# Routing of the experts written out with batched moments, and the state-space scan over both channel chunks in one run

## The edit

Routing: the loop of the device is gone and all 8 groups are written out. The moments are taken in three batches, of 1, 3 and 4 groups; GpSimd raises a whole batch to the power and multiplies mean and inverse root into a shift. Normalising moves from VectorE to ScalarE (scale and shift), as do the copies of the logits and of the order; the second copy of the transposed group is dropped. The row buffers grow from 2 to 6, and logits, exponentials, order and the transposed group get two buffers each. The largest logit is taken from the list of the largest 8 rather than by a reduction of its own, the exponential subtracts it through its bias, and the denominator is summed over the 8 exponentials of that list. Scan: the two chunks of 512 become one scan over 1024 elements. Where the second chunk begins, its decay is 0, so that nothing of the first chunk runs on; from the second span on ScalarE computes the decay of that one element by itself and adds decay times carried value to the input. The cut diff (removed lines only where they help):

```diff
@@ -986,34 +986,37 @@
     G = 4
     N = TILES // G
     HT = TILES // 2
+    RING = 6
+    BATCHES = ((0,), (1, 2, 3), (4, 5, 6, 7))
...
-        rows = m.sb("rows", [P, 2, G, ROW])
-        xnT = m.sb("xnT", [P, DC, GROUP])
...
+        rows = m.sb("rows", [P, RING, G, ROW])
+        lg = m.sb("lg", [P, 2, G, EXPERTS])
+        top = m.sb("top", [P, 2, G, TOP])
+        top_less = m.sb("top_less", [P, 2, G, TOP])
+        top_ex = m.sb("top_ex", [P, 2, G, TOP])
+        neg = m.sb("neg", [P, 2, G])
...
+        pT = m.ps("pT", [P, 2, DC, BANK])
         pL = m.ps("pL", [P, 2, BANK])
+        pV = m.ps("pV", [P, 2, BANK])
...
         @block.gpsimd
         def _(pool):
             pool.memset(mhalf[:, :], -0.5).then_inc(consts, 1)
             pool.iota(ranki[:, :], [[-P, TILES]], base=TOK, channel_multiplier=-1).then_inc(consts, 1)
+            pool.wait_ge(consts, 2)
+            for b, of in enumerate(BATCHES):
+                at = slice(of[0] * G, (of[-1] + 1) * G)
+                pool.wait_ge(var_ready, b + 1)
+                pool.tensor_tensor(rstd[:, at], mom[:, 5, at], mhalf[:, at], ALU.pow).then_inc(rstd_ready, 1)
+                pool.wait_ge(rstd_ready, b + 1)
+                pool.tensor_tensor(shift[:, at], mom[:, 4, at], rstd[:, at], ALU.mult).then_inc(shift_ready, 1)
...
         @block.scalar
         def _(act):
+            def norm(n):
+                act.wait_ge(shift_ready, batch_of(n) + 1)
+                if n >= RING:
+                    act.wait_ge(stored[n % RING], 32 * (n // RING))
+                for q in range(G):
+                    k = n * G + q
+                    act.activation(rows[:, n % RING, q, 0:D], x_sb[:, tile_at(n, q), :], ACT.Identity,
+                                   scale=rstd[:, k:k + 1], bias=shift[:, k:k + 1]).then_inc(xn_ready, 1)
             def copy_xnT(n):
+                act.wait_ge(turned, n + 1)
+                act.activation(xnT_all[:, :, n * GROUP:(n + 1) * GROUP], pT[:, n % 2, :, :], ACT.Copy)\
+                   .then_inc(xnT_ready, 1)
+            def copy_logits(n):
+                act.wait_ge(logits, n + 1)
+                if n >= 2:
+                    act.wait_ge(val_ready, n - 1)
+                    act.wait_ge(exp_ready, n - 1)
+                act.activation(lg[:, n % 2, :, :].rearrange("p g e -> p (g e)"), pL[:, n % 2, 0:G * EXPERTS],
+                               ACT.Copy).then_inc(lg_ready, 1)
+            def exponentials(n):
+                act.wait_ge(less_ready, n + 1)
+                act.activation(top_ex[:, n % 2, :, :], top_less[:, n % 2, :, :], ACT.Exp).then_inc(top_exp, 1)
+                act.wait_ge(neg_ready, n + 1)
+                if n >= 2:
+                    act.wait_ge(weights, n - 1)
+                for q in range(G):
+                    e = act.activation(ex[:, n % 2, q, :], lg[:, n % 2, q, :], ACT.Exp, bias=neg[:, n % 2, q:q + 1])
+                e.then_inc(exp_ready, 1)
+            def keep_order(n):
+                act.wait_ge(val_turned, n + 1)
+                act.activation(order[:, n * 256:n * 256 + 256], pV[:, n % 2, 0:2 * P], ACT.Copy).then_inc(kept, 1)
+            norm(0)
+            norm(1)
+            for i in range(N + 2):
+                if i < N:
+                    copy_xnT(i)
+                if 1 <= i <= N:
+                    copy_logits(i - 1)
+                if i + 2 < N:
+                    norm(i + 2)
+                if 1 <= i <= N:
+                    exponentials(i - 1)
+                if i >= 2:
+                    keep_order(i - 2)
+            act.wait_ge(xnT_ready, N)
             act.wait_ge(kept, N)
...
         @block.vector
         def _(dve):
+            own = Chain(dve, dve_own)
+            def moments(b):
+                of = BATCHES[b]
+                at = slice(of[0] * G, (of[-1] + 1) * G)
+                for n in of:
+                    for q in range(G):
+                        own(dve.bn_stats(stats[:, n * G + q, :], x_sb[:, tile_at(n, q), :]))
+                own.settle()
+                own(dve.tensor_tensor(mom[:, 0, at], stats[:, at, 1], stats[:, at, 4], ALU.add))
+                own(dve.tensor_tensor(mom[:, 1, at], stats[:, at, 1], stats[:, at, 4], ALU.subtract))
+                own(dve.tensor_tensor(mom[:, 2, at], stats[:, at, 2], stats[:, at, 5], ALU.add))
+                own.settle()
+                own(dve.tensor_tensor(mom[:, 3, at], mom[:, 1, at], mom[:, 1, at], ALU.mult))
+                own(dve.tensor_scalar(mom[:, 4, at], mom[:, 0, at], -0.5, None, ALU.mult))
+                own(dve.tensor_scalar(mom[:, 2, at], mom[:, 2, at], 1.0 / D, LN_EPS, ALU.mult, ALU.add))
+                own.settle()
+                dve.scalar_tensor_tensor(out=mom[:, 5, at], in0=mom[:, 3, at], scalar=0.25, in1=mom[:, 2, at],
+                                         op0=ALU.mult, op1=ALU.add).then_inc(var_ready, 1)
+            def spread(a, n):
+                return a.rearrange("p (g a) -> p g a", a=1).to_broadcast([P, G, n])
+            def route(n):
+                s = n % 2
+                dve.wait_ge(lg_ready, n + 1)
+                if n >= 2:
+                    dve.wait_ge(exp_ready, n - 1)
+                for q in range(G):
+                    own(dve.max(top[:, s, q, :], lg[:, s, q, :]))
+                own.settle()
+                dve.tensor_tensor(top_less[:, s, :, :], top[:, s, :, :], top[:, s, :, 0:1].to_broadcast([P, G, TOP]),
+                                  ALU.subtract).then_inc(less_ready, 1)
+                dve.tensor_scalar(neg[:, s, :], top[:, s, :, 0], -1.0, None, ALU.mult).then_inc(neg_ready, 1)
+                for q in range(G):
+                    own(dve.match_replace(left[:, q, :], top[:, s, q, :], lg[:, s, q, :], NEG))
+                own.settle()
+                own(dve.tensor_tensor(mask[:, :, :], left[:, :, :], lg[:, s, :, :], ALU.not_equal))
+                dve.wait_ge(top_exp, n + 1)
+                own(dve.tensor_reduce(den[:, :], top_ex[:, s, :, :], AX.X, ALU.add))
+                own.settle()
+                if n >= 2:
+                    dve.wait_ge(val_turned, n - 1)
+                rk = rank[:, :].rearrange("p (h t) -> p h t", h=2)[:, :, n * 2:n * 2 + 2]
+                dve.tensor_tensor(val[:, s, :, :, :].rearrange("p t h e -> p h t e"),
+                                  mask[:, :, :].rearrange("p (h t) e -> p h t e", h=2),
+                                  rk.rearrange("p h (t a) -> p h t a", a=1).to_broadcast([P, 2, 2, EXPERTS]),
+                                  ALU.mult).then_inc(val_ready, 1)
+                own(dve.reciprocal(rden[:, :], den[:, :]))
+                dve.wait_ge(exp_ready, n + 1)
+                own(dve.tensor_tensor(exm[:, :, :], ex[:, s, :, :], mask[:, :, :], ALU.mult))
+                own.settle()
+                dve.tensor_tensor(rows[:, n % RING, :, D:ROW], exm[:, :, :], spread(rden[:, :], EXPERTS),
+                                  ALU.mult).then_inc(weights, 1)
+            moments(0)
             dve.wait_ge(consts, 2)
             dve.tensor_copy(rank[:, :], ranki[:, :]).then_inc(rank_ready, 1)
             dve.wait_ge(rw_turned, 1)
+            dve.tensor_copy(rwT[:, :, :], pT[:, 1, :, 0:EXPERTS]).then_inc(rwT_ready, 1)
+            moments(1)
...
+            for n in range(N):
+                route(n)
+                if n == 0:
+                    moments(2)
+            dve.wait_ge(val_ready, N)
             dve.wait_ge(weights, N)
...
+            def turn_group(n):
+                pe.wait_ge(xn_ready, n * G + G)
+                if n == 1:
+                    pe.wait_ge(rwT_ready, 1)
+                if n >= 2:
+                    pe.wait_ge(xnT_ready, n - 1)
...
+                        at = n * GROUP + q * P
+                        mm = pe.matmul(pL[:, n % 2, q * EXPERTS:(q + 1) * EXPERTS], xnT_all[:, c, at:at + P],
                                        rwT[:, c, :], start=(c == 0), stop=(c == DC - 1))
                 mm.then_inc(logits, 1)
...
+            turn_group(0)
+            pe.wait_ge(rwT_ready, 1)
+            for i in range(N + 2):
+                if i + 1 < N:
+                    turn_group(i + 1)
+                if i < N:
+                    logits_of(i)
+                if i >= 2:
+                    turn_order(i - 2)
...
-    B_RING, C_RING, H_RING, HC_RING, D_RING = 4, 2, 4, 3, 4
+    B_RING, C_RING, H_RING, HC_RING, D_RING = 4, 2, 4, 3, 2
...
+        first_decay = m.sb("first_decay", [P, 2])
         pC = m.ps("pC", [P, 2, BANK])
-        pD = m.ps("pD", [P, D_RING, BANK])
+        pD = m.ps("pD", [P, D_RING, DC, BANK])
...
         @block.scalar
         def _(act):
             act.wait_ge(consts, 1)
+            act.wait_ge(zeroed, D_RING)
             def decays(b, k):
                 n = k % STATES
+                act.wait_ge(h_ready, b * STEPS + (max(k - D_RING + 1, 0) + 1))
+                if k >= STATES:
+                    act.wait_ge(carried, b * KEPT + (max(k - STATES - 1, 0) + 1))
```

(143 more changed lines are left out.)

17 lines of the change are left out of this document (3 added, 14 removed).

## What the kernel has to compute

```python
# routing (runs twice): 64 experts, the 8 largest are kept
x = layernorm(x)
logits = x @ router_w.T
probs = softmax(logits)
topk_w, topk_ids = top_k(probs, 8)
topk_w = topk_w / sum(topk_w)
# each expert then takes its first 128 tokens
# state space (runs once): 256 channels x 16 states, along 2048 positions of 2 batches
x = layernorm(x)
A_bar = exp(delta[..., None] * A)
Bx = (delta * x)[..., None] * B_sel[:, :, None, :]
all_h = associative_scan(h[t] = A_bar[t] * h[t-1] + Bx[t])
y = sum(C_sel[:, :, None, :] * all_h, axis=-1) + D_param * x
```

## Baseline

| what | value |
|---|---|
| median of 3 runs | 3098.38 us (3093.67 to 3107.34) |
| the profiled execution: its own time | 3095.87 us |
| the profiled execution: span in the trace | 3094.0 us |
| VectorE, TensorE, ScalarE, GpSimd busy over the span | 2392.9, 2468.7, 1630.4, 1003.4 us |
| first routing, 1578 to 1671 us: VectorE, TensorE, ScalarE, GpSimd busy | 69.60, 48.97, 18.05, 8.10 us |
| second routing, 2619 to 2712 us: the same | 69.60, 48.97, 18.05, 8.07 us |
| granted TensorE clock in both routings | 0.50 |
| scan, 2181 to 2598 us: VectorE, GpSimd, TensorE, ScalarE busy | 406.50, 389.51, 278.69, 185.47 us |

### One profiled run, no edit

The page is one execution under the profiler, slowest core; times in us unless marked ns, Lnnn a source line. Parts: engine busy times, 40 slices in busy tenths (PEclk is TensorE's granted clock), DMA queues, the critical chain, the costliest instruction groups (busy, mean ns, idle before and its releaser), DMA issues. The chain is left out here.

```text
span 3094.0 us, 55311 instructions
## 1 busy us (share of the span) xinstructions
PE 2468.7 (80%) x14814; PEld 1125.1 (36%) x14814; DVE 2392.9 (77%) x4079; ACT 1630.4 (53%) x3174; POOL 1003.4 (32%) x758
## 2 busy tenths in 40 slices
PE   7698999999999999999766977736576766587773
PEld 4322333333322333332253566612122223546662
DVE  6798999999999999999168833338899998794333
ACT  3247788787877888788612322226444443222221
POOL 3400000000000000000201466652898995035672
PEclk9779999999999999999866999967899998589996
DMA  4414111111111111110523099770433331135997
GB/s 148 122 42 142 48 46 41 39 39 47 47 48 46 38 38 44 47 46 26 174 88 122 18 231 236 176 110 12 108 107 103 109 109 39 60 93 135 239 246 202
DMA packets 255280, 294.88 MB, mean 95 GB/s; under 512 B 39120, under 2 KB 210448, under 8 KB 254928
## 3 DMA queue, kind: packets, MB, share of 16 engines
q1 hardware_dynamic: 213280, 234.30, 25.8%
q0 software_dynamic: 33104, 46.42, 8.3%
q10 hardware_dynamic: 8544, 10.11, 1.1%
HBM read 223.35 MB, written 66.75 MB: 94 GB/s over the span
## 5 line engine op out<-in xcount | busy, mean ns | idle before, releaser
L732 DVE TENSOR_REDUCE att_mx<-att_pR 128x1 f32<-128x512 f32 x2048 | 1267.0, 683 | 75.0 <-PE att_pR L775 74.7
L713 ACT ACTIVATE att_probs<-att_pS 128x512 f32<-128x512 f32 x2048 | 1064.5, 602 | 261.0 <-PE att_pS L805 260.4
L805 PE MATMUL att_pS<-att_q,att_k 64*128 64x512 bf16 (+1 forms) x2048 | 705.2, 382 | 0.3 <-ACT att_probs L713 0.2
L822 PE MATMUL att_pA<-att_probs,att_vh 128*17 128x512 f32 x4096 | 544.5, 604 | 8.4 <-ACT att_acc_sb L694 8.0
L775 PE MATMUL att_pR<-att_ks,att_qs 64*128 64x512 bf16 x1024 | 402.8, 394 | 48.3 <-DMA att_k<-key_parts 27.1
L775 PE MATMUL att_pR<-att_k,att_q 64*128 64x512 bf16 x1024 | 402.3, 393 | 0.7 <-DVE att_mx L732 0.7
L805 PE MATMUL att_pS<-att_qs,att_ks 64*128 64x512 bf16 (+1 forms) x2048 | 399.3, 379 | 0.2
L2109 PE MATMUL sc_pY<-sc_hc,all_ident 128*128 128x512 f32 x512 | 264.9, 642 | 131.4 <-DVE sc_hc L2066 111.9
L1993 POOL TENSOR_TENSOR sc_bh<-ssm_du,sc_b 128x1024 f32<-128x1024 f32 x128 | 298.4, 2353 | 15.5 <-DVE sc_hc L2066 9.4
L775 PEld LDWEIGHTS att_pR<-att_ks,att_qs 64*128 64x128 bf16 x1024 | 95.6, 93 | 561.6 <-DVE att_mx L732 490.1
L657 POOL TENSOR_TENSOR att_neg<-att_mx,att_minus 128x16 f32<-128x16 f32 x32 | 7.1, 222 | 853.0 <-DVE att_mx L740 853.0
(11 more groups left out here) (291 smaller groups left out, 3502.8 us busy)
## 6 DMA issues: line engine op xcount, KB each, us to landing
sc_b<-scan_rows SPq DMA_DIRECT2D x128, 256.0 KB, 3.3
expert_sum<-att_zeros SPq DMA_DIRECT2D x4, 4224.0 KB, 21.7
att_qs<-query_parts SPq DMA_DIRECT2D x192, 64.0 KB, 2.2
att_q<-query_parts SPq DMA_DIRECT2D x192, 64.0 KB, 2.2
f1e_wgu<-in_w_gate SPq DMA_DIRECT2D x64, 192.0 KB
f1e_wgu<-in_w_up SPq DMA_DIRECT2D x64, 192.0 KB
f2e_wgu<-in_w_gate SPq DMA_DIRECT2D x64, 192.0 KB
f2e_wgu<-in_w_up SPq DMA_DIRECT2D x64, 192.0 KB
```

The source lines that it names most:

```text
L713: act.activation(probs[:, k % (2 * HALF), :], bank(place(k)), ACT.Exp, scale=float(DK) ** -0.5).then_inc(expd, 1)
L732: dve.tensor_reduce(mx4[s][:, k // QC, k % QC:k % QC + 1], pR[:, (s + k) % 3, :], AX.X, ALU.max).then_inc(maxed, 1)
L805: mm = pe.matmul(bank(place(k)), kk[rows, t * P:(t + 1) * P], q[rows, c * GROUP:(c + 1) * GROUP], start=not half, stop=bool(half))
L822: mm = pe.matmul(pA[32 * c:32 * c + DK + 1, :], vh[s][:, t, :], probs[:, (HALF * g + j) % (2 * HALF), :], start=(t == 0), stop=(t == KT - ...
```

## Measured

Faster: a run takes 2.3% less time than it did.

The changed kernel takes 3030.28 us (median of 4 runs, 3022.74 to 3032.50) against 3100.76 us for the kernel before (median of 4): a ratio of 0.9773, 95% interval 0.9756 to 0.979. The profiled execution took 3029.57 us, its span is 3027.5 us.

A forecast was written before the change was run, and what follows sets the result against it. VectorE set routing's pace before; TensorE was to set it after, with VectorE nearly full in the scan. From 3098 us, 50 us off for two routings and 5 us for the scan gave 3043 us, within 3022 to 3068.

The forecast's parts named there:

- 50 us from routing: Both routings: 10.5 us a group falls to 6.6, 27 us a routing, less 2 to 3 for batches; 25 us remain, twice.
- VectorE sets routing's pace: Routing before the change: VectorE sets the pace, one group taking 10.5 us, VectorE busy for 69.60 of 93 us.
- TensorE's pace of 6.27 us, set at 6.6 us: Routing after the change: TensorE's 6.27 us of work a group becomes the pace, about 6.6 us with its waits.
- VectorE's selection, estimated at 4.5 to 5 us: Routing after the change: 4.5 to 5 us of selection left on VectorE, about the same on ScalarE.
- The batches' cost, put at 2 to 3 us a routing: Routing: the batches of 12 and 16 tiles delay the second and fifth group, 2 to 3 us.
- The scan's term of at most 5 us: Scan: one run of 1024 for two saves at most one fixed part, some 0.04 us in each of 128 steps.
- The feared chain of ScalarE's carry: Scan: carry puts about 0.8 us on VectorE's path in 96 steps; with routing gaining nothing, 3175 us; slower 0.04.

## Afterwards

### Why the forecast time was nearly right and its reason only half

The forecast was 3043 us, 50 us from routing and 5 us from the scan; measured were 3030.28 us, and by the traces 60.1 us from the two routings and 9.7 us from the scan, with 3.3 us lost elsewhere. That VectorE sets routing's pace held for its chain of work and waits together, and not for its load, which filled 69.8 of 97.4 us.

**The main cause is the order of the work, not the work moved off VectorE.** The forecast had both: VectorE loses normalising and two copies, and round trips are cut; its sum took TensorE as the pace once VectorE was relieved. With normalising, both copies and the moments of each group put back on VectorE, the kernel still took 3032.43 us, a routing 68.1 us, in spite of VectorE being busy for 60.7 us of it. With the same work in the order of the kernel before on all engines (moments and normalising one group ahead, with the copy of the last group's expert order between them), it took 3073.07 us and a routing 88.5 us. So the order is worth 20.4 us of a routing's 30.4 us. Another 97.4 - 88.5 = 8.9 us stay even in the old order: the operations that were dropped (the reduction for the maximum, the wide subtraction, the wide sum and ScalarE's second copy), the deeper buffers and the written-out code, which no run told apart. VectorE's own work makes up 6.5 us of these (69.8 to 63.3 us busy). Moving work to ScalarE was not needed for the measured time: with only normalising and the two copies put back it was 3029.14 us. That is partly an offset, as the same edit shortened the pause behind the large batch by 2.7 us and lengthened the groups behind it by 2.4 us. What the move would give in the old order no run shows.

In the kernel before VectorE stood idle for 97.4 - 69.8 = 27.6 us of a routing. In each group it asked GpSimd for an inverse root and ScalarE for exponentials and then stood, up to 1.2 and 0.9 us, until they came; the exponentials stood behind ScalarE's copies of the next group, which had only just been normalised. With the groups normalised up to four ahead and all the work on VectorE, it finds both done: 7.4 us of idle time are left. The Trainium skill, page Perfetto Trace Analysis, section Optimizing Scalar/DVE Operations, says that offloading to ScalarE may make sense where VectorE is saturated; at 69.8 of 97.4 us it was not, and the 3029.14 us without the offloading agree. The same page of the Trainium skill, section Optimization Strategy, says to find the gaps on the engine and make what they wait for start sooner; the 20.4 us bear it out.

**TensorE's pace of 6.27 us, set at 6.6 us, was too slow.** The forecast added the rows of three groups of matmuls. Their ends overlap: at the lower clock (granted 0.50, 1.2 GHz) a group takes 5.49 us from logits to logits, with TensorE busy all the time. And the clock did not stay: 0.50 before, it was granted as 0.65 and 0.60 over the two routings. The logits of a group took 3.57 us at 0.50, and 1.90 us where 1.00 was granted. So TensorE was the pace, as forecast, in only two of the seven steps between logits (5.47 and 5.49 us); in the next one, of 4.47 us, ScalarE was busy throughout. Outside the one long step of 13.87 us the mean was 4.64 us. The length of a routing does not follow the clock alone: with all the work back on VectorE it was granted as 0.54 and 0.53, at 68.1 and 68.0 us. VectorE's selection, estimated at 4.5 to 5 us, was too long as well: with normalising and both copies back on VectorE it runs without a pause at 5.55 us a group, of which those three take 2.08 us, so that the selection takes 3.5 us; with the moments that stay on VectorE, its whole work in the changed kernel is 41.4 us, or 5.2 us a group.

**The batches' cost, put at 2 to 3 us a routing, was three times that or more.** With the batch of four groups taken ahead of the first selection, where VectorE is idle for 9.9 us, the kernel took 3011.60 us, and the routings 56.5 and 60.1 us in place of 67.0 and 67.9: the batch costs 7.8 to 10.5 us a routing where the change put it. The forecast counted the batch's own delay and left out that ScalarE, working in order, holds the exponentials of the second group behind a normalising that waits for the batch. This miss and that on the pace pull against each other. By an estimate from the steps between logits, 7 x (6.6 - 4.64) = 13.7 us a routing came on top from the pace, and 13.87 - 4.64 = 9.2 us went to the batch where 2 to 3 us were allowed, so about half of the one is made up for by the other. That the forecast came within 13 us of the time is in part luck.

**The scan's term of at most 5 us was half of what came.** The forecast allowed 0.04 us a step, a figure that no row read ahead of it shows. Two carried scans of 512 took 2.42 us of VectorE's time (232.2 us for 96 pairs), one of 1024 takes 2.31 us (221.9 us for 96), 0.11 us less, and the 32 steps without a carry save 0.05 us each; together about 12 us, of which 9.7 us reached the end. The feared chain of ScalarE's carry cost 1.7 us in all. The Trainium skill, page Perfetto Trace Analysis, section Optimizing Scalar/DVE Operations, states an overhead of about 60 ns for each VectorE operation on SBUF and 125 ns on PSUM, and that grouping can help. The savings of 0.11 and 0.05 us lie near these two figures, but the decay was in PSUM in both, so only the first agrees with the figure for PSUM.

Left open: the 3.7 us that the stretch behind the second routing takes more in the changed kernel (382.7 against 379.0 us). In the other seven profiled kernels it took 378.3 to 384.7 us, and the longest stood behind a routing of 68.0 us and one of 88.4 us alike, so nothing ties it to the new routing.

### What to carry to other kernels

A busy engine with repeated gaps of about a microsecond wants its requests made earlier before it wants work taken away: here the same work on the same engine took 68.1 or 88.5 us by order alone. Before moving work to another engine, compare the busy time with the stage's length, and put the moved work back once to see whether the move did anything. Try that again when the next limit is gone: with the pause removed, a group took 4.47 us with the work on ScalarE, against 5.55 us in the kernel that had it on VectorE. When work is batched, place the batch where its engine waits anyway, and check what stands behind it in the queues of the engines that wait for it.

### What the runs showed of the hardware

- ScalarE takes 2.07 us to normalise four tiles of 256 elements, VectorE 1.38 us. The Trainium skill, page Trainium Architecture — The Big Picture, section The five engines, in one table, has VectorE up to about three times as fast on simple arithmetic; here it is 1.5 times.
- GpSimd's power takes 1.04 us for 4 columns, 2.27 us for 12 and 2.90 us for 16, so a batch costs it less per column, yet the batch of 16 delays its first user by 1.9 us more than one of 4.
- A ScalarE activation of one element on each of 128 partitions, with scale and bias from SBUF, took 386 ns in the scan, where a copy of two elements took 206 ns.
